# Layer 0 experts by a table of slots; layer 3 context keys and values made inside the top-32 attention, cross attention there in three steps

**Profiler page.** How to read it: one execution, slowest core, us unless ns; L and a number is a source line. 1 busy time by engine, 2 the same in 40 slices (tenths; PEclk the granted TensorE clock), 3 DMA queues, 4 the chain that set the end, 5 groups by cost and what they waited for, 6 DMA issues and landing times. The chain is left out here.

```text
span 2658.1 us, 35910 instructions
## 1 busy us (share of the span) xinstructions
PE 1915.9 (72%) x11203; PEld 1113.3 (42%) x11215; DVE 1755.9 (66%) x5567; ACT 1152.6 (43%) x3155; POOL 716.7 (27%) x640
## 2 busy tenths in 40 slices
PE   6987869663877999979987875555555555556777
PEld 2644427342344666644353543333333333323343
DVE  5235313158765666647746577999999999964554
ACT  3653332151314666641232654455455455542312
POOL 1200060405433333310033311333333333331130
PEclk7988889875988999989997896566666566667878
DMA  4000001120000000000100000000000000000000
GB/s 185 2 1 0 26 27 30 35 122 0 2 2 1 1 1 0 0 0 0 65 27 1 1 1 0 1 1 1 1 1 1 1 1 1 1 1 0 0 0 16
DMA packets 10065, 37.04 MB, mean 14 GB/s; under 512 B 1755, under 2 KB 7008, under 8 KB 8752
## 3 DMA queue, kind: packets, MB, share of 16 engines
q1 hardware_dynamic: 7856, 31.69, 3.0%
q0 software_dynamic: 2048, 3.38, 0.6%
HBM read 30.11 MB, written 5.77 MB: 13 GB/s over the span
## 5 line engine op out<-in xcount | busy, mean ns | idle before, releaser
L3576 PE MATMUL psum<-work 32*128 32x256 f32 x512 | 130.8, 656 | 296.3 <-ACT work L3671 296.3
L3723 DVE MATCH_REPLACE8 work<-work 128x256 f32<-128x256 f32 x768 | 305.0, 406 | 0.0
L3771 POOL TENSOR_TENSOR work<-work 128x1024 f32<-128x1024 f32 x64 | 150.6, 2353 | 509.5 <-ACT work L3671 509.5
L3720 DVE MAX8 work<-work 128x8 f32<-128x256 f32 x768 | 266.3, 407 | 0.0
L3576 PEld LDWEIGHTS psum<-work 32*128 32x128 f32 x512 | 77.7, 311 | 323.3 <-ACT work L3671 165.8
L675 POOL TENSOR_TENSOR work<-work 128x256 f32<-128x256 f32 (+2 forms) x144 | 133.3, 944 | 259.0 <-DVE work L935 259.0
L865 ACT ACTIVATE work<-work 128x128 f32<-128x128 f32 (+1 forms) x320 | 144.9, 454 | 38.0 <-PE psum L735 25.2
L336 DVE RECIPROCAL work<-work 128x256 f32<-128x256 f32 x36 | 63.0, 1751 | 111.1 <-ACT work L406 110.8
L3671 ACT ACTIVATE work<-work 128x256 f32<-128x256 f32 x256 | 128.4, 501 | 0.0
L3599 PE MATMUL psum<-work,tiles 128*8 128x256 f32 x512 | 117.1, 610 | 14.0 <-ACT work L3680 14.0
L3773 POOL TENSOR_TENSOR work<-work 128x1024 f32<-128x1024 f32 x64 | 121.1, 1892 | 6.2 <-DVE work L3745 1.2
(11 more groups left out here) (604 smaller groups left out, 4688.2 us busy)
## 6 DMA issues: line engine op xcount, KB each, us to landing
big_weights<-L0f_dram SPq DMA_DIRECT2D x1, 6053.5 KB, 25.9
big_weights<-L_dram SPq DMA_DIRECT2D x1, 5892.0 KB, 18.2
big_weights<-L_dram SPq DMA_DIRECT2D x1, 4952.5 KB, 17.4
big_weights<-L_dram SPq DMA_DIRECT2D x1, 2091.0 KB, 21.9
big_weights<-L_dram SPq DMA_DIRECT2D x1, 1630.5 KB, 11.9
big_weights<-L0f_dram SPq DMA_DIRECT2D x1, 1630.5 KB, 6.3
slots_in<-tiles SPq DMA_DIRECT2D x1, 1280.0 KB, 9.0
residual<-x_dram SPq DMA_DIRECT2D x1, 1024.0 KB, 4.8
```

The source lines that it names most:

```text
L3576: mm = nc.tensor.matmul(scores(n)[:, u, :], qb[head, tile % 2, u % 2 * P:(u % 2 + 1) * P], kb[head, tile % 2, :], start=True, stop=True, t ...
L3720: ch.step(v.max(top8[:, n % 2, u, r, :], src[:, u, :]))
L3723: ins = v.match_replace(raw[:, n % 2, u, :], top8[:, n % 2, u, r, :], src[:, u, :], REPLACED)
L3771: ch.link(g.tensor_tensor(mine, mine, rest[:, n % 2], ALU.subtract))
```

**Timings so far.**

| | before |
|---|---|
| time, median of 3 runs | 2645.77 us (2643.96 to 2646.51) |
| the profiled execution: time, span | 2659.91 us, 2658.1 us |
| busy: PE, DVE, ACT, POOL | 72%, 66%, 43%, 27% |
| granted TensorE clock, mean | 0.795 |

**Computes.**

```python
def _L0_ffn_ref(x, router_w, rg, ru, rd, sg, su, sd):      # E = 8 experts, K = 2
    T = b * s                                              # 2048 tokens
    capacity = max(int(CAP_FACTOR * T / E), 1)             # 320
    xf = x.reshape(T, h)
    xn = xf * jax.lax.rsqrt(jnp.mean(xf * xf, axis=-1, keepdims=True) + eps)
    probs = jax.nn.softmax(xn @ router_w.T, axis=-1)
    topk_p, topk_i = jax.lax.top_k(probs, K)
    rw = topk_p / jnp.sum(topk_p, axis=-1, keepdims=True)
    ...
    order = jnp.argsort(~sel, axis=1, stable=True)
    dispatch = order[:, :capacity]
    xg = xf[dispatch]                                      # 8 x 320 rows
    gate = jax.nn.silu(jnp.einsum('ech,ehi->eci', xg, rg))
    up = jnp.einsum('ech,ehi->eci', xg, ru)
    eout = jnp.einsum('eci,eih->ech', gate * up, rd)
    contrib = eout * (w * valid)[..., None]
    routed = jnp.zeros_like(xf).at[dispatch.reshape(-1)].add(contrib.reshape(-1, h))
    shared = jax.nn.silu(x @ sg) * (x @ su) @ sd
    return shared + SCALE * routed.reshape(b, s, h)

def _L3_attn_ref(x, Wq, bq, Wk, bk, Wv, bv, Wo, bo):       # 16 heads of 8, K = 32
    ...
    scores = jnp.einsum('bhsd,bhtd->bhst', q, k) / scale
    top_s, top_i = jax.lax.top_k(scores, kk)
    probs = jax.nn.softmax(top_s, axis=-1)
    ...

def _L3_xattn_ref(q, k, v, Wq, bq, Wk, bk, Wv, bv, Wo, bo):  # k = v = the context
    Q = (q @ Wq.T + bq).reshape(b, tq, N_HEAD, HEAD_DIM).transpose(0, 2, 1, 3)
    K = (k @ Wk.T + bk).reshape(b, tk, N_HEAD, HEAD_DIM).transpose(0, 2, 1, 3)
    V = (v @ Wv.T + bv).reshape(b, tk, N_HEAD, HEAD_DIM).transpose(0, 2, 1, 3)
    scores = jnp.einsum('bhqd,bhkd->bhqk', Q, K) / jnp.sqrt(jnp.float32(HEAD_DIM))
    hepos_mask = (kidx[None, :] - hoff[:, None]) % STRIDE != 0   # head h sees keys h, h+16, ...
    scores = jnp.where(hepos_mask[None, :, None, :], -jnp.inf, scores)
    attn = jax.nn.softmax(scores, axis=-1)
    ...
    return out @ Wo.T + bo
```

**Modification.** In the experts of layer 0, tokens are turned to rows and multiplied by the router in one matmul each, and their power is summed by ACT on the turned rows. Instead of scattering tokens, DVE marks for each of the 32 token columns (16 tiles, two choices) the slot in a pair of one-hot tables, PE multiplies these into a table that tells for each slot the token row and choice, and DVE turns that into row numbers. POOL then fetches each expert's rows with three indirect DMAs, and stores its outputs with three indirect DMAs to one row per token and choice; the two choices are brought back by eight plain loads behind the last store. That cleared area is 2048 rows twice instead of 2560 rows once. In layer 3 the context's keys and values, with bias and mask, are made in eight pieces of 512 columns inside the first 16 groups of the top-32 attention (PE, ACT, then POOL). The cross attention has its sequences unrolled; one sequence's two query tiles are handled by one 512-wide instruction where there were two 256-wide ones, and PE turns sequence t - 2 and mixes sequence t - 3 while it scores sequence t. Lines that the change removes are left out below, since they stand above.

```diff
...
+                rows = c.choice_rows[j * N:(j + 1) * N, :].rearrange("(p r) x -> p (r x)", p=P)
+                sp.dma_start(rows, zeros).then_inc(c.slots_cleared.sem, 16)
...
+    GROUPS = -(-CAP // P)
+    HIGH = GROUPS * E
+    LAST = float(HIGH * P - 1)
     FT = 4
+    PAIRS = 2 * NT
...
+            sp.wait_ge(c.tokens_copied.sem, c.tokens_copied.at(TURNS))
+            sp.dma_start(token_rows, xt).then_inc(c.tokens_stored.sem, 16)
             for j in range(2):
+                sp.wait_ge(c.rows_stored[j].sem, c.rows_stored[j].at(16 * GROUPS * E // 2))
+            for i in range(NC):
+                t = slice(4 * i, 4 * i + 4)
+                for j in range(2):
+                    sp.dma_start(back[:, j, t, :], rows_by_choice[:, j, t, :]).then_inc(c.choices_loaded[i].sem, 16)
 
         @block.gpsimd
         def _(pool):
+            def fetch(e):
+                for k, (_, size) in enumerate(M):
+                    h = GROUPS * e + k
+                    nc.gpsimd.indirect_dma_start(xs[0:size, h, :], None, c.token_rows,
+                                                 bass.IndirectOffsetOnAxis(from_row[0:size, h:h + 1], 0),
+                                                 bounds_check=N - 1, oob_is_err=False).then_inc(c.rows_fetched[e].sem, 16)
+
+            def store(e):
+                pool.wait_ge(c.rows_ready.sem, c.rows_ready.at(e + 1))
+                for k, (_, size) in enumerate(M):
+                    h = GROUPS * e + k
+                    nc.gpsimd.indirect_dma_start(c.choice_rows, bass.IndirectOffsetOnAxis(to_row[0:size, h:h + 1], 0),
+                                                 ys[0:size, e % 2, k, :], None, bounds_check=2 * N - 1, oob_is_err=False) \
+                        .then_inc(c.rows_stored[e % 2].sem, 16)
+
             for n in range(NU):
                 if by_pool[n]:
                     pool.wait_ge(c.up_copied.sem, c.up_copied.at(pool_n(n)))
                     nc.gpsimd.tensor_tensor(hid[:, n % 8, :], gate[:, n % 2, :], up[:, n % 2, :], ALU.mult) \
                         .then_inc(c.hidden_by_pool.sem, 1)
+            pool.wait_ge(c.tokens_stored.sem, c.tokens_stored.at(16))
             pool.wait_ge(c.slots_cleared.sem, c.slots_cleared.base)
+            pool.wait_ge(c.slots_listed.sem, c.slots_listed.at(1))
+            for e in range(4):
+                fetch(e)
+            for e in range(E):
+                store(e)
+                if e + 4 < E:
+                    fetch(e + 4)
...
+                _, out = turned(t // TURN)
+                mm = nc.tensor.matmul(out[:, t % TURN, :], c.HN[:, t * P:(t + 1) * P], turner, start=True, stop=True)
+                if t % TURN == TURN - 1 or t == NT - 1:
+                    mm.then_inc(c.tokens_turned.sem, 1)
...
+            def sum_places():
+                pe.wait_ge(c.places_marked.sem, c.places_marked.at(2))
+                for n in range(PAIRS):
+                    mm = nc.tensor.matmul(ps_table, low_hot[:, n, :], marks[:, n].rearrange("p k h -> p (k h)"),
+                                          start=(n == 0), stop=(n == PAIRS - 1))
+                mm.then_inc(c.places_summed.sem, 1)
+
+            def turn_slots(e):
+                pe.wait_ge(c.rows_fetched[e].sem, c.rows_fetched[e].at(16 * GROUPS))
+                if e >= 2:
+                    pe.wait_ge(c.slots_copied.sem, c.slots_copied.at(e - 1))
+                for k, (lo, size) in enumerate(M):
+                    mm = nc.tensor.transpose(c.psum[:, 6 + e % 2, lo:lo + size], xs[0:size, GROUPS * e + k, :],
+                                             ident[0:size, 0:size])
...
+                if (kind, e, t) == ("r", 0, 0):
+                    turn_slots(0)
+                if kind == "r" and t == 2 and e + 1 < E:
+                    turn_slots(e + 1)
                 if kind == "r" and t == 0:
+                    pe.wait_ge(c.slots_copied.sem, c.slots_copied.at(e + 1))
+                if n < 3:
+                    pe.wait_ge(c.tokens_copied.sem, c.tokens_copied.at((3, 4, TURNS)[n]))
...
+                if n == 3:
                     positions()
+                if n == 9:
+                    sum_places()
...
+            for t in range(NT):
+                if t % TURN == 0:
+                    act.wait_ge(c.tokens_copied.sem, c.tokens_copied.at(t // TURN + 1))
+                ins = nc.scalar.activation(square[:, t, :], xt[:, t, :], ACT.Square, accum_out=power[:, t:t + 1])
+            ins.then_inc(c.squared.sem, 1)
+            act.wait_ge(c.squared.sem, c.squared.at(1))
+            nc.scalar.activation(std, power, ACT.Sqrt, bias=c.w("epsf"), scale=1.0 / P).then_inc(c.rooted.sem, 1)
...
+            for g in range(TURNS):
+                dve.wait_ge(c.tokens_turned.sem, c.tokens_turned.at(g + 1))
+                n, out = turned(g)
+                ch.step(v.tensor_copy(logits[:, TURN * g:TURN * g + n, :], out[:, :, P:]))
+                v.tensor_copy(xt[:, TURN * g:TURN * g + n, :], out[:, :, 0:P]).then_inc(c.tokens_copied.sem, 1)
+            ch.step(v.reduce_sum(row_rank, c.w("upper"), AX.X))
+            ch.step(v.tensor_scalar(edges, c.w("position")[:, 0:HIGH + 1], float(P), None, ALU.mult))
...
+            slots = slot.rearrange("p j t -> p (j t)")
+            each = lambda x, width: x.unsqueeze(2).broadcast_to([P, PAIRS, width])
+            ch.step(v.tensor_scalar(keep, slot, LAST + 0.5, None, ALU.is_le))
+            ch.link(v.tensor_tensor(above, each(slots, HIGH + 1),
+                                    edges.unsqueeze(1).broadcast_to([P, PAIRS, HIGH + 1]), ALU.is_ge))
+            ch.step(v.tensor_tensor(high_hot, above[:, :, 0:HIGH], above[:, :, 1:], ALU.subtract))
+            ch.link(v.reduce_sum(high, above[:, :, 1:], AX.X))
+            ch.step(v.tensor_scalar(marks[:, :, 0, :], high_hot, row_rank, None, ALU.mult))
+            ch.link(v.scalar_tensor_tensor(low, high, -float(P), slots, ALU.mult, ALU.add))
+            ch.step(v.tensor_tensor(marks[:, :, 1, :], high_hot, each(c.w("position")[:, 0:PAIRS], HIGH), ALU.mult))
+            for j in range(2):
+                t = slice(j * NT, (j + 1) * NT)
+                v.tensor_tensor(low_hot[:, t, :], c.w("position")[:, 0:P].unsqueeze(1).broadcast_to([P, NT, P]),
+                                low[:, t].unsqueeze(2).broadcast_to([P, NT, P]), ALU.is_equal) \
+                    .then_inc(c.places_marked.sem, 1)
             ch.link(v.tensor_tensor(weight, weight, keep, ALU.mult))
             ch.clear()
             v.memset(m, 0.0).then_inc(c.slots_chosen.sem, 1)
 
+            def list_rows():
+                ranks, pairs = ps_table[:, 0:HIGH], ps_table[:, HIGH:]
+                dve.wait_ge(c.places_summed.sem, c.places_summed.at(1))
+                ch.step(v.tensor_scalar(empty, ranks, 0.0, 65536.0, ALU.is_equal, ALU.mult))
+                ch.step(v.tensor_scalar(late, pairs, NT - 0.5, -float(N), ALU.is_ge, ALU.mult))
+                ch.link(v.tensor_scalar(place, pairs, float(P), float(P), ALU.mult, ALU.add))
+                ch.link(v.tensor_tensor(place, place, ranks, ALU.subtract))
+                ch.step(v.tensor_tensor(token, place, late, ALU.add))
+                ch.link(v.tensor_tensor(place, place, empty, ALU.add))
+                ch.step(v.tensor_copy(from_row, token))
+                ch.link(v.tensor_copy(to_row, place))
+                ch.clear()
+                v.memset(m, 0.0).then_inc(c.slots_listed.sem, 1)
+
+            def take_slots(e):
+                dve.wait_ge(c.slots_turned.sem, c.slots_turned.at(e + 1))
+                v.tensor_copy(xe[:, e * CAP:(e + 1) * CAP], c.psum[:, 6 + e % 2, 0:CAP]).then_inc(c.slots_copied.sem, 1)
...
+    context_k, context_v = c.T[:, 1, :], c.T[:, 2, :]
+    PIECES = 2 * NC
...
+            def project_context(n, t):
+                pe.wait_ge(c.qk_taken.sem, c.qk_taken.at(t // 2 + 2))
+                if t > 10:
+                    pe.wait_ge(c.outputs_kept.sem, c.outputs_kept.at((t - 11) // NG + 1))
+                if n < NC:
+                    mm = nc.tensor.matmul(bank(7), c.w("L3x_wk"), c.CT[:, n * CH:(n + 1) * CH], start=True, stop=True)
+                else:
+                    for i in range(4):
+                        lo = (4 * (n - NC) + i) * P
+                        mm = nc.tensor.matmul(bank(7)[:, i * P:(i + 1) * P], c.CT[:, lo:lo + P], c.w("L3x_wv"),
+                                              start=True, stop=True)
+                mm.then_inc(c.proj_ready.sem, 1)
...
+                if piece_at(t) is not None:
+                    project_context(piece_at(t), t)
...
+            def take_context(n):
+                act.wait_ge(c.proj_ready.sem, c.proj_ready.at(n + 1))
+                bias = c.w("L3x_bk") if n < NC else 0.0
+                nc.scalar.activation(piece(n), bank(7), ACT.Identity, bias=bias).then_inc(c.product_taken.sem, 1)
...
+            def mask_context(n):
+                pool.wait_ge(c.product_taken.sem, c.product_taken.at(n + 1))
```

(138 more changed lines are left out.)

249 lines of the change are left out of this document (49 added, 200 removed).

**Effect.** Faster: a run takes 2.4% less time than it did.

| | time of the whole program, us | runs |
|---|---|---|
| before | 2644.86 (2642.35 to 2646.51) | 4 |
| after | 2579.28 (2576.89 to 2584.36) | 4 |
| ratio | 0.9756, 95% interval 0.9741 to 0.9771 | |

The change saves 65.6 us. The forecast was 87 us, or 2558 with a range of 2545 to 2574: faster as foretold, but outside the range.

What follows compares the result with a forecast made beforehand. No single engine was taken to bound the changed parts: layer 0's experts wait for transfers, layer 3's cross attention for hand-overs. Experts 48, projections 3.4, pipeline 37, less 1 for pieces, gave 87 us saved: 2558 us, between 2545 and 2574.

Steps and rivals of the forecast that it cites:

- The scattered and loaded slots' wait of 26.6 us leaves the path: Layer 0 experts: PE's wait behind 32 scatters goes, since POOL's three fetches for expert 0 run during shared units; 26.6 us.
- The shorter start gives 3 us: Start of layer 0's experts: 16 matmuls in place of 48 should save 3 us.
- The gathered rows cost PE 21.4 us: Layer 0 experts: PE's 21.4 us wait behind 32 more row transfers should leave the path, as stores go out expert by expert.
- Nothing new reaches PE in the experts beyond 6 us: Layer 0 experts, costs set against the gain: table matmuls 3 us, DVE's marks 2, more slot transposes 1.
- The table on PE: Layer 0 experts: the table's 32 matmuls on PE were charged 3 us.
- DVE's marks: Layer 0 experts: marking some 7,300 elements a row takes DVE about 9 us, of which 2 reach PE.
- The other stages stay as they are: Stages outside layer 0's experts and layer 3: the prediction's sum holds no term for them.
- The cross attention's pipeline falls from 75.5 to 38 us, set by DVE's work: Layer 3: DVE's 35 us of work nearly without waits, plus 3 us of filling and draining; saves 37 us.
- The halved projections: Layer 3 cross attention: half of the eight projected pieces, 6.7 us up to the pipeline, leave it; saves 3.4 us.
- The pieces cost the top-32 attention 1 us: Layer 3 top-32 attention: eight pieces cost PE, ACT and POOL 1 to 3 us each per 11.6 us group; charged 1 us.
- The feared case: Top-32 attention: pieces break double buffering, holding DVE 93 us; with expert 0's rows 13 us late, 2664 us; slower had chance 0.02.

**Why the prediction was wrong by 21 us.**

The change made the kernel 65.6 us faster, a ratio of 0.9756 (0.9741 to 0.9771), where 87 us were forecast. Two things make the gain. **The cross attention of layer 3 falls from 94.2 to 47.9 us: with this part alone the kernel took 2600.35 us, 43.4 less. The experts of layer 0 fall from 227.6 to 197.8 us, 26.7 of it the wait of PE for the slots that were scattered and loaded: with this part alone the kernel took 2622.46 us, 21.3 less.** The two together are 64.7 of 65.6. The forecast was too high mainly because it counted 21.4 us for a wait for gathered rows that was a standstill of ACT in one execution: in a second profile of the same kernel, used below as the measure of before, the gathered rows cost 8.6 us.

Step by step:

- **"The scattered and loaded slots' wait of 26.6 us leaves the path": right.** PE turned expert 0's rows without a wait, and the first routed matmul came 58.5 us after PE's start in the stage for 88.5, 30.0 less: 26.7 the wait and 3.3 the rest. With the row fetches held back until PE waited 31.8 us again, the stage grew by 32.0.
- **"The shorter start gives 3 us": right in sum, wrong in its parts.** The first shared unit came 5.9 us after PE's start for 14.2, so 8.3 us were won, but PE then waited 4.5 us, since ACT had 16 squares and two table loads to do before it could take the first gate. The forecast had no such wait.
- **"The gathered rows cost PE 21.4 us": the step that failed.** The wait's releaser was DVE, not a DMA, and the prediction put it down to the gather. In a second profile of the unchanged kernel it was not there: the stage took 227.6 us and not 242.3, PE idled 6.7 us for the gathered rows and lost about 1.9 more behind it. In the profiled execution ACT had stood still for 25.7 us, 22 of them with its input ready. Why it did stays open. The same execution was 15 us above the kernel's median, which the measured times beside the profile already told. This step is some 13 us of the miss (21.4 less 8.6).
- **"Nothing new reaches PE in the experts beyond 6 us": wrong in kind.** ACT's 32 scalings of the identity, 9.4 us in one piece, used to lie under PE's wait for the slots. With that wait gone they stood between PE and the first routed units: a wait of 3.7 us and then matmuls at half speed, 1.27 us for 0.70. So the part behind the first routed unit took 126.7 us for 126.4, though the gather's 8.6 were gone from it. With the scalings spread over earlier units, that part took 119.7 and the kernel 2569.75 us. That accounts for 7.0 of the 8.9 given back; that the rest is the 24 transposes for 20 is only argued. The table on PE took 0.97 us for a forecast 3. DVE's marks took 11.2 us for a forecast 9, but of the 2 us that were let through to PE only a wait of 0.4 shows.
- **"The other stages stay as they are": wrong.** Layer 1, which the change doesn't touch, grew by 13.5 us. In its cross attention (+6.4) DVE waited twice, 2.8 and 2.7 us, at the first instruction of a pass of its loop, and behind the first of these waits the granted clock was 0.83 over 20 us for 1.00. The stall came in each of the five traces in which DVE's code up to there is the change's, not with the old experts, and not when 100 instructions were added to DVE's code ahead of it, which brought the stage from 345.6 back to 339.3 us. So where DVE's code lies sets it. It goes with a fetch of instructions: the queue that carries them moved 9 packets in the 120 us around the two stalls, and none there in the four traces without them. The self attention (+5.5) and the small experts of layer 1 (+1.6) have no new wait. The same instructions of the self attention took 270.7 to 281.7 us over nine traces, the longer ones with the lower granted clock (0.82 at 270.7 us, 0.76 at 281.7). With the old experts they took 274.4 to 278.4 and with the new ones 270.7 to 281.7, and what sets the clock in one execution stays open, so these 7 us can't be given to the change as a lasting cost.
- **"The cross attention's pipeline falls from 75.5 to 38 us, set by DVE's work": right in mechanism, 5 us short.** It took 32.7. The bound had been DVE's busy 35 us, "less with wider instructions"; DVE was busy 26.3 of 35 us, 3.38 for each sequence without a gap. The wait of 4.4 to 4.6 us that DVE had for each sequence's scores was gone, and the granted clock rose from 0.65 to 0.90. How much of this the wider instructions, the unrolling and the context values made elsewhere gave each, no run separates. The halved projections gave about the forecast 3.4, and the stretch behind won 1.9 that was not forecast.
- **"The pieces cost the top-32 attention 1 us": right within that.** 785.9 us for 786.2, DVE busy 789.8 of 824 as before. The feared case, in which they break the double buffering, did not come.

The miss in one sum: experts -18 (gather about -13, scalings -7, smaller terms +2), layer 1 -13.5, layer 3 +9 (cross attention and the stretch behind it +7.8, top-32 +1.3); 87.4 - 22.6 = 64.8, against 65.6 measured. The forecast left 16 us of room above it, and the experts and layer 1 together missed by 31.7; the 9 us that layer 3 gave beyond the forecast hid part of that.

**What to carry to other kernels.**

Before a wait of one profiled execution is priced, compare that execution with the kernel's median, and look at what the releaser itself was waiting for: a transfer's wait ends on a DMA, and one that ends on an engine which had idled as long belongs to something else. When a wait is removed, list the work that was hidden under it on every engine, above all long runs of one engine's instructions placed "where nothing happens", and spread them first. A change of an engine's code length can cost or give back several microseconds in an untouched loop further on (here 6 of 2579), so a forecast to within half a per cent needs a term for it.

**What the hardware showed that was not expected.**

- **A loop that stalls by the position of its code.** 2.66 to 2.99 us before the first instruction of a pass of DVE's loop, twice in the stage, in five traces with the new experts; none in the three with the old experts, and none with the new ones and 100 more instructions of DVE ahead. DVE took the branch back at 945.4 us and went on at 948.4, where the run with 100 more instructions took 0.4 us for the same. The queue of instructions moved 90 packets (91 in one trace) with the stalls and 80 or 81 without, and the nine more lay in the 120 us that hold the two stalls. The Trainium skill, in Runtime: NRT & Kernel Launch, Instruction fetch mechanics, says that a taken branch whose target lies outside the current two-page window forces a fetch before execution goes on. The traces agree with that: both branches that jump back stall, the third, which leaves the loop, does not, and packets of instructions move at both stalls. How far back the target of the branch lies, no run measures.
- **POOL slows beside DVE.** A multiplication of 128x512 takes POOL about 1.27 us (its masks inside the top-32 attention, and the same products just before, at 332.95). While DVE made the marks, one took 1.96 us, the next 2.02, and two took 5.99. Timeline of both engines, after:

```profile
339.10 1.96 POOL L1867 TENSOR_TENSOR work<-work 128x512 f32<-128x512 f32 x1 [4.88 <-ACT work L2006]
...
342.48 6.63 DVE L2083 TENSOR_TENSOR tiles<-small_weights,tiles 128x2048 bf16<-128x2048 f32 x2
...
344.25 5.99 POOL L1867 TENSOR_TENSOR work<-work 128x512 f32<-128x512 f32 x2 [0.55 <-ACT work L2006]
...
1619.08 1.27 POOL L3871 TENSOR_TENSOR tiles<-tiles,big_weights 128x512 f32<-128x512 f32 x1
```

  The Trainium skill, in GPSIMD Engine Reference, 1. Specifications, has GpSimd's SBUF interfaces shared with VectorE, with contention when VectorE's instruction has two SBUF inputs. The marks' instruction has two, and the trace agrees.
- **The same instructions, 270.7 to 281.7 us.** Layer 1's self attention spent 97 to 133 us of its time at the lower of TensorE's two clock levels (1.2 GHz), with nothing in its code changed. Each us more at the lower level went with 0.3 us more of the stage (an estimate from the two ends of the nine traces: 11.0 us for 36.9).
- **A standstill of ACT of 25.7 us** in one of the nine profiled executions, 22 of them with its input ready, with DVE and PE standing behind it.
